# Each A pair of matmuls issued once, and other rounds for the projection units, in an audio tower on one core

### Which function is being tuned?

```python
q = hidden_states @ V_Q @ U_Q + bias_q
k = hidden_states @ V_K @ U_K + bias_k
v = hidden_states @ V_V @ U_V + bias_v
...
qm = jnp.einsum('bhsd,dr->bhsr', q, M_U)
km = jnp.einsum('rd,bhtd->bhrt', M_V, k)
attn = jnp.einsum('bhsr,bhrt->bhst', qm, km) * scale
attn = jax.nn.softmax(attn, axis=-1)
out = jnp.einsum('bhst,bhtd->bhsd', attn, v)
```

### Which lines change?

The pair of an A tile is issued once. The projection units stand behind other B tiles: in the first group behind tiles 4, 5 and 8, in the second behind 4, 8, 12, 15 and 19, in the third behind 4, 7, 9, 13 and 17. VectorE has the norm of the attention output behind B tile 4 of each group, statistics behind tiles 5 to 8 or 6 to 9 in some groups, and the joining of the maxima (`max_parts`) at A tile 15.

```diff
-WARM_A, WARM_B = 2, 1
...
 PRE_AFTER = (
-    {3: (0,), 5: (1,), 10: (2,)},
-    {2: (3,), 6: (4,), 10: (5,), 14: (6,), 18: (7,)},
-    {2: (8,), 5: (9,), 8: (10,), 12: (11,), 16: (12,)},
+    {4: (0,), 5: (1,), 8: (2,)},
+    {4: (3,), 8: (4,), 12: (5,), 15: (6,), 19: (7,)},
+    {4: (8,), 7: (9,), 9: (10,), 13: (11,), 17: (12,)},
 )
...
             def a_tile(g, n, s):
                 c, j, n2 = n // (2 * J), n % (2 * J) // 2, n % 2
-                for q in WARM_A * (0, 1):
+                for q in range(2):
                     r = slice(64 * q, 64 * q + KROWS)
                     ins = mm(slot(s, TP)[:, q, :], qs[r, g, NF * c + TP * j:NF * c + TP * j + TP],
                              ks[r, g, NF * c + HC * n2:NF * c + HC * n2 + HC])
                 ins.then_inc(a_done, 1)
             def b_tile(g, k, s):
                 i, n, c = k // HG, k % HG // HP, k % HP
-                for q in WARM_B * (0, 1):
+                for q in range(2):
```

### What does the profiler show before the change?

The page is one execution under the profiler, slowest core; times in us unless marked ns, Lnnn a source line. Parts: engine busy times, 40 slices in busy tenths (PEclk is TensorE's granted clock), DMA queues, the critical chain, the costliest instruction groups (busy, mean ns, idle before and its releaser), DMA issues.

```text
span 3331.2 us, 61146 instructions
## 1 busy us (share of the span) xinstructions
PE 3079.3 (92%) x24816; PEld 1650.6 (50%) x24816; DVE 2097.9 (63%) x3777; ACT 1684.3 (51%) x2355; POOL 695.8 (21%) x1369
## 2 busy tenths in 40 slices
PE   7878999999999999999999999999999999999977
PEld 4433455454645445464544545455454645454545
DVE  3537666676666666666666666566676666667635
ACT  1114654646464464646455463554646464555642
POOL 1151231313022131303113130131313022020211
PEclk7877999999999899999989999698999999999989
DMA  5331111101020110111011110111101010100000
GB/s 136 112 112 50 59 32 42 43 22 53 17 62 20 47 39 22 53 31 55 16 48 35 33 49 24 36 31 43 43 22 53 18 57 19 51 25 20 9 8 8
DMA packets 121080, 137.68 MB, mean 41 GB/s; under 512 B 29505, under 2 KB 109722, under 8 KB 118798
## 3 DMA queue, kind: packets, MB, share of 16 engines
q1 hardware_dynamic: 118620, 126.22, 12.9%
q0 software_dynamic: 1280, 7.08, 0.9%
q10 hardware_dynamic: 898, 0.47, 0.1%
HBM read 77.84 MB, written 55.30 MB: 40 GB/s over the span
## 4 chain that ended last, share of the span: by engine, by line
PE 80%; DVE 10%; ACT 4%; issue 3%; DMA 2%; SPq 1%; POOL 1%; DVEq 0%; ACTq 0%; POOLq 0%
PE ps L1134 75%; DVE negp L950 7%; ACT big L759 2%; PE ps L1220 2%; ACT hn L724 1%; PE ps L1312 1%; SPq L407 1%; DVE st L895 1%; DMA hn<-h_scratch 1%; DMA h_scratch<-h0t 1%; DVE rest L1050 1%; PE ps L1172 0%; DMA melS<-in_melT 0%; PE ps L1268 0%; DVE h0t L1078 0%
## 5 line engine op out<-in xcount | busy, mean ns | idle before, releaser
L950 DVE TENSOR_REDUCE negp<-ps 125x2 f32<-125x750 f32 x1152 | 1070.2, 936 | 586.8 <-PE ps L1134 561.2
L759 ACT ACTIVATE big<-ps,wsc 125x750 f32<-125x750 f32 x1152 | 1011.6, 886 | 436.4 <-PE ps L1134 425.1
L1134 PE MATMUL ps<-ks,qs 48*125 48x375 f16 x4608 | 644.7, 361 | 55.7 <-DVE negp L950 20.1
L1134 PE MATMUL ps<-big,V 125*32 125x188 f32 (+1 forms) x9216 | 592.5, 343 | 25.0 <-issue 24.2
L1134 PE MATMUL ps<-qs,ks 50*125 50x375 f16 x2304 | 416.0, 358 | 48.2 <-DVE negp L950 39.4
L1050 DVE SCALAR_TENSOR_TENSOR rest<-ps,fb,h1s 128x375 f32<-128x375 f32 (+1 forms) x448 | 251.6, 603 | 318.4 <-PE ps L1134 317.3
L1134 PEld LDWEIGHTS ps<-ks,qs 48*125 48x125 f16 x4608 | 235.4, 137 | 408.1 <-issue 206.6
L511 POOL TENSOR_TENSOR h0t<-h0t,onrm 125x384 f32<-125x384 f32 x48 | 48.1, 1002 | 1698.5 <-DVE onrm L981 1698.5
L774 ACT ACTIVATE h1s<-ps,fb,wsc 128x375 f32<-128x375 f32 (+1 forms) x448 | 272.5, 659 | 214.3 <-PE ps L1134 214.3
L1134 PEld LDWEIGHTS ps<-big,V 125*32 125x32 f32 x9216 | 202.9, 110 | 262.5 <-issue 181.2
L787 ACT ACTIVATE th<-xg 128x375 f32<-128x375 f32 (+1 forms) x224 | 115.6, 516 | 400.3 <-DVE xg L1054 400.3
(11 more groups left out here) (187 smaller groups left out, 3274.8 us busy)
## 6 DMA issues: line engine op xcount, KB each, us to landing
v_scratch<-vtmp SPq DMA_DIRECT2D x16, 1125.0 KB
V<-v_scratch SPq DMA_DIRECT2D x48, 375.0 KB
ks<-qk_scratch SPq DMA_DIRECT2D x288, 46.9 KB, 2.6
qs<-qk_scratch SPq DMA_DIRECT2D x288, 46.9 KB, 2.0
qk_scratch<-parts SPq DMA_DIRECT2D x32, 375.0 KB, 4.8
h_scratch<-h0t SPq DMA_DIRECT2D x16, 562.5 KB
hn<-h_scratch SPq DMA_DIRECT2D x16, 562.5 KB
h0t<-h_scratch SPq DMA_DIRECT2D x16, 562.5 KB
```

The lines of the kernel that those rows point to most:

```text
L759: nc.scalar.activation(probs[:, i % 2, 2 * c:2 * c + 2, HC * n:HC * n + HC], slot(s, TP), ACT.Exp, scale=wsc[0:TP, 21:22]).then_inc(exp_do ...
L950: V_.tensor_reduce(negp[:, 2 * n:2 * n + 2], slot(s, TP), axis=AX.X, op=MAX, negate=True).then_inc(max_done, 1)
L1134: return nc.tensor.matmul(o, l, r, start=start, stop=stop)
```

### What were the times without the change?

| | before |
|---|---|
| median of 2 runs | 3358.99 us |
| the profiled execution's own time | 3333.06 us |
| its span in the profile | 3331.2 us |
| mean granted TensorE clock | 0.943 of full speed |
| busy: PE, PEld | 3079.3 us (92%), 1650.6 us (50%) |
| busy: DVE, ACT, POOL | 2097.9 us (63%), 1684.3 us (51%), 695.8 us (21%) |
| chain of waits, by engine | PE 80%, DVE 10%, ACT 4%, issue 3%, DMA 2% |
| chain of waits, by line | PE L1134 75%, DVE L950 7%, ACT L759 2% |

### What was predicted before the run?

Outside the mixture of experts it took TensorE, not VectorE, as the limit on average. Saving 40 + 98 = 138 us, less some 80 us for the clock, gave 3335 less 58, about 3280 us, range 3170 to 3440.

### Faster or slower?

The edit hardly moved the run time (+0.44%).

The kernel after takes 3340.78 us, the median of 43 runs, where the kernel before took 3331.5 us in 42 runs. The ratio is 1.0044, with a 95% interval of 1.0024 to 1.0064: about 15 us slower, small but measured. The granted clock moved far more. It was 0.861 to 0.886 in the 43 runs of after and 0.943 in the profile of before.

The account below looks back on a forecast made before the run.

Parts of the forecast that it names:

- A plain round falls back from 1.08 us to VectorE's 1.01: Score-tile rounds outside the expert layer: TensorE drops to 0.91 us, VectorE's 1.01 us then limits, worth 0.07 us a round.
- half of the rounds save the whole 0.17 us: Rounds with a projection unit or transposition, and those behind: TensorE still ends last; both halves sum to 138 us.
- The moved projection units count as nothing extra: Units moved into rounds where VectorE has norms, statistics or maxima parts: counted as nothing, a few us per clip at best.
- The clock takes back some 80 us: TensorE's granted clock: without the repeated pair, VectorE or ScalarE waits leave TensorE emptier, costing some 80 us.
- The strongest way to the other side: Thinner rounds: clock falls in further places, 200 us in all, about 3400 us or more; slower by over 2% given 0.33.

### Why was the prediction wrong?

The main cause of the outcome, a kernel 0.4% slower where 1.6% faster was forecast, is the granted TensorE clock. The single A pair saves about what was forecast, but TensorE is at 1.2 GHz for 916 us of the profile instead of 383 us, and that takes the saving back and more. With the pair issued twice again, and nothing else changed, the kernel took 3278 us at a clock of 0.949 (ratio to before 0.986); with it once, 3341 us at 0.876 (1.0044). Clips are counted from 0 to 15 here, and figures per clip are from clips 1 to 14 of one profile of each kernel; that of the change is of an execution 34 us above its median.

**A plain round falls back from 1.08 us to VectorE's 1.01, and half of the rounds save the whole 0.17 us, 138 us in all: right in size.** At the full clock a third group of 24 rounds takes 37.3 us with the pair once and 39.8 with it twice, a second group 33.3 against 36.0. That is 0.10 and 0.11 us a round, where 138 us are 0.12. VectorE's 1.01 us was not the floor, though: with the pair once the plain round in the timeline takes 0.91 us and VectorE makes two maxima in 1.86 us. The split of the rounds into halves was not measured. For the first group no kernel with the pair once in all of its rounds had a clip at the full clock throughout; if it saves 2.3 to 2.8 us like the others, the pair is worth 7.5 to 8 us a clip, an estimated 120 to 128 us in all.

**The moved projection units count as nothing extra: wrong.** With the new places alone the kernel had 0.986 of the time of before, 47 us less. At the full clock the three groups of a clip are 1.9, 0.4 and 1.0 us shorter. That a unit fills TensorE where it would otherwise wait for VectorE is my reading of it; no kernel moved one unit alone. The places do a second thing that I had not thought of: with the pair once in the old places the median of four runs was 3484 us, so that with the single pair the new places were worth some 140 us. That size is loose, because one of the four runs took 3369 us.

**The clock takes back some 80 us: the step that failed.** The term was named and its sign was right; it measured more than twice that. From the kernel with the pair twice to the change the time rose by some 61 us (ratio to before 0.986 to 1.0044), and with the estimated 120 to 128 us saved beneath it the clock took back some 180 to 190 us. The interval of the first ratio alone makes this uncertain by 24 us either way. A second way to it agrees: the clock fell from 0.949 to 0.876 (medians of the runs), which is some 490 us more at 1.2 GHz, and in a third group each us at 1.2 GHz cost 0.38 us (56.8 us with 51.8 us of it low, against 37.3 us with none), so an estimated 185 us. I had read from the profile of before that the clock falls behind a wait, and sized the term by more such falls. What I had not asked is how it comes back. About two thirds of the extra time at 1.2 GHz is in the third groups (31.7 us a clip in the change, 6.8 with the pair twice, of 47.4 and 8.5 in all). At the start of the third group, behind the expert layer, the clock falls in both kernels, in 14 clips of 14 with the pair once and in 11 with it twice. Where it fell with the pair twice there, it was back after 3.4 to 17.1 us in clips 1 to 13 of the three kernels that have it so (before, the new places alone, and the repeat in the third group alone), but for one clip of before (64.9 us). In the change it lasted 54.6 us in seven of 14 clips, with TensorE busy 55.08 of 56.80 us. So a TensorE that the records show as busy did not have to get the clock back.

**The strongest way to the other side, 25 us more per clip at the lower level for 12 us each, 3400 us: its mechanism came.** The middle clips had 33.8 us more at 1.2 GHz (47.4 against 13.6), at 0.38 us each 13 us a clip. It ended at 3341 and not at 3400 mainly because the places brought 47 us that no side of the sum had. That the time lies near the middle of the stated range is luck: two terms were too small, with opposite signs. The sum is -47 for the places, some -125 for the pair and some +187 for the clock, +15 us; the last term is what closes it, and the clock readings above give the same size.

That the clock is the cause, and not only goes along with the time, is shown by a kernel that adds work: the change with the pair repeated in 23 of a clip's 72 rounds, those in which the clock fell and came back in the traces, took 3202 us at a clock of 0.942, ratio 0.9714 to before (3309 us on that chip), with less than 14 us on end at 1.2 GHz in clips 1 to 13. With the same number of pairs repeated in the third groups instead it had 0.9945 at 0.903, so the gain goes by the clock and not by the amount of work. Issuing the B pair twice instead of the A pair took 3273 us at 0.952, ratio 0.9931, so a second pair holds the clock in either tile of the round.

My next theory, that the cost of the single pair lies in the third group, fell as well. With the pair twice only there the kernel took 3314 us (one of ten runs 3633 us at a clock of 0.724, whose cause no trace shows), with it twice only in the two other groups 3251 us. In the new places the fall at the border of the first and second group, rounds 22 to 26, appears only where the pair is single there. Why the fall behind the expert layer lasts 54.6 us in one clip and 13.7 in another of the same kernel, with the same instructions, stays open. In the change the seven long ones began 4.98 to 5.02 us behind the third group's first exponential, and the short ones at 4.68 to 4.98 or 5.44 to 5.49 us, one of them less than 0.01 us before the earliest long one. In the kernel that has the third group single and the others not, falls began at 4.5 to 4.7 or 5.2 to 5.8 us and none lasted. So the exact moment seems to decide between two outcomes in the change, and what the earlier groups do shifts that moment. That is argued from the traces; no kernel moved the moment alone, and it isn't the whole of it: with the pair once in the old places two falls that began at 10.6 us lasted 47.8 us, and in the kernel before, pair twice, one at 4.8 us lasted 64.9 us.

### What carries over to other kernels?

Before a repeated or seemingly useless matmul is removed, look at the row of the granted clock and at how long TensorE takes to get from 1.2 back to 2.4 GHz behind each of its waits; a saving of 0.1 us a round, 7.5 to 8 us a clip, is lost when one fall in a clip stays for 50 us. The repetition wasn't needed everywhere: it was enough to keep it in the rounds where the traces showed the clock fall and come back. Those rounds have to be read again when other work moves: in the old places the falls began in other ones. And a change with two parts wants both timed alone: here one was worth 1.4%, the other cost 1.9%, and together they looked like nothing.

### What did the runs show of the hardware that was not expected?

A TensorE whose records leave hardly a gap can stay at 1.2 GHz: 55.08 us busy of 56.80 at a granted clock of 0.54, with 312 matmuls. The same 24 rounds with 48 matmuls more, in the kernel that repeats the pair in the third group alone, got the full clock back after 13.7 us in 13 clips out of 13 (clips 1 to 13; in clip 14 after 44.4 us). It isn't only that group: in the same kernel a second group with the pair once stayed at 0.50 for all of its 55.5 us, TensorE busy 55.1 of them, where its others at the full clock took 34.2 us. The Trainium skill, page "TensorE: Matmul & The Clock Gate", section "What's actually happening", has the clock gate set by how busy TensorE has recently been. The traces agree on the falls looked at here, which stand behind stretches with waits. In after, windows of 2 us behind the expert layer:

```profile
1878.00:1880.00 2.00, 1.15 (x10) 0.85 (x8) 0.82 (x2) 0.00 (x0) 0.00 (x0) 1.00 0.00 0
1880.00:1882.00 2.00, 1.22 (x8) 0.44 (x8) 2.00 (x3) 0.75 (x1) 0.00 (x0) 0.97 0.24 54
1882.00:1884.00 2.00, 1.91 (x10) 1.33 (x9) 1.41 (x2) 1.88 (x3) 0.00 (x0) 0.50 0.91 259
```

On the way back they agree only if what a record calls busy is not what the gate goes by, as the 55.08 us busy at 0.54 show. What makes the difference was not tried.

The time at 1.2 GHz costs less than half of itself: 0.38 us per us in a third group. One part of it stands in the timelines: a plain round takes 0.91 us at 2.4 GHz and 1.59 us at 1.2 GHz, less than twice as long, which is 0.43 us per us. The rest may be time in which TensorE would have waited for VectorE's 0.94 us a tile in any case; that part was not measured.
